# Flag hits in fp32, a buffer of its own for the last body's result rows, and the map of positions read in place by TensorE

## The chip, the cores and the metric

The kernel runs on one core of a Trainium2 chip. The metric is device time in microseconds (us), the median of a few executions. One further execution was profiled; all rows below come from it.

The engines are TensorE (PE in the rows; its weight loads are PEld), VectorE (DVE), ScalarE (ACT), GpSimd (POOL) and SyncE (SP). Each works through its own queue of instructions in order and waits on semaphores for the others.

## The reference

A graph of 100000 nodes with 48 features and 25000 edges, sorted by destination. Four layers follow each other; each sums messages over edges into nodes, adds the input and normalises:

```python
    def _L0_gnn_ref(x, edge_index, edge_weight):   # K = 10 steps
        deg_w = jax.ops.segment_sum(edge_weight, row, num_segments=N_NODES)
        norm = edge_weight / (deg_w[row] + 1e-10)
        def step(h, _):
            msg = jax.ops.segment_sum(norm[:, None] * h[col], row, num_segments=N_NODES)
            h_new = (1.0 - ALPHA) * msg + ALPHA * x
            return (h_new, None)
...
    x = _layernorm(x + _L0_gnn_ref(x, edge_index, edge_weight), axis=-1)
    x = _layernorm(x + _L1_gnn_ref(x, src, dst, edge_weight, L1_gnn_weight, L1_gnn_bias), axis=-1)
    x = _layernorm(x + _L2_gnn_ref(x, edge_index, L2_gnn_W, L2_gnn_b), axis=-1)
    x = _layernorm(x + _L3_gnn_ref(x, edge_index, edge_attr_40, edge_weight, node_type_119, node_vec, ...), axis=-1)
    return x
```

Layer 1 multiplies the sums by a weight matrix, layer 2 scales by degrees and applies a relu, and layer 3 gates each message by a small network of the edge's 40 attributes, by a table of node types and by a cosine of the distance, and normalises twice.

## The kernel before

**Tiling.** The edges are padded to 196 tiles of 128. Fourteen tiles are a chunk, two chunks (u = 0 and 1) are a body, and there are 7 bodies. In the sort at the start a group is half a chunk: 7 tiles, so 28 groups, with h = 0 and 1 taking turns with two sets of buffers.

**The first 730 us: sorting the edges.** Three loops over the 28 groups run on TensorE, VectorE and ScalarE. A histogram counts edges by key. Then the flag stage (functions `active`) marks the keys whose edges carry anything on: VectorE compares keys (L1339), TensorE looks the keys up in a table (`look_up`, L2053, 14 matmuls), VectorE picks the hits (`pick`, L1344) into `hit16`, TensorE sums them over the partitions (`column_sums`, L2069, 7 matmuls with the hits as weights), ScalarE copies the sums (L1050) and scales one-hot rows by them (L1056), and TensorE counts them (`count_edges`, L2044, 49 matmuls). On TensorE the order is sums of group g, look-up of group g + 1, count of group g. The rank stage (functions `ranks`) is alike, with `pick` writing an fp32 tile `hit`, and ends each group on VectorE with the group's places (`rank_index`, L1478).

Beside all this GpSimd runs its own queue. It fetches 14 x 14 tiles of node rows with indirect DMAs (function `at_nodes`, L767, 196 instructions, one for each tile), which need nothing of the sort. Then it takes each chunk, waits for the chunk's places from the rank stage, and scatters its 14 tiles into the sorted table (function `records`, L771, 196 instructions). The stages after the sort read that table.

**The middle.** Bodies of the steps and layers: GpSimd gathers rows, VectorE scales them, TensorE sums them within tiles (L2283), carries sums over tile borders (L2302, function `complete`), VectorE finishes. For `complete` ScalarE copies 128 columns of the table of positions `cont_m` into `cont_s` ahead of time (function `positions`, L1166), since the body's number is in a register. Of the seven bodies only those with edges that carry on are run in the passes; here there are two of them, called j = 0 and j = 1. The other five ("side" bodies, 10 chunks) run between passes, and their result rows are scattered by GpSimd from `side_a` and `side_b` (function `scatter_side`, L771) at the end.

**The end.** In layer 3 a chunk's result rows stand in `ob`, two chunks wide, until GpSimd has scattered them into `out` (function `final_rows`). Body j = 1 writes the same space as body j = 0. The guard is the copy of the row numbers into `oidx` (function `final_index`, L981): it comes after the scatters of body 0 have landed, and VectorE waits for it (`finish`, L1766) before it computes the chunk's result. GpSimd's queue at the end reads: gathers of bodies 0 and 1, scatters of side chunks 8 and 9, scatters of body 0, copy of row numbers, scatters of body 1.

Of the kernel before, what the change touches and what calls it, by code (L numbers as in the profile page):

```python
# [121 lines left out]
def build(nc, node_table, x_dense, x_turned, edge_table, index_cols, src_cols, edge_rows, cf_in, ch_in, w1, b1, w2t, b2,  # L122
          g1t, gb1, g2t, gb2, embt, adaptt, gamma, beta, out):
    with ExitStack() as ctx:
# [73 lines left out]
        hit16 = [arena16(17024 + b * GC, GC) for b in range(2)]  # L198
# [53 lines left out]
        cont_s = sb("cont_s", [SPLIT, 2, P], BF16)  # L252
# [10 lines left out]
        oidx = sb("oidx", [P, 2, CH], I32)  # L263
# [59 lines left out]
        s_aggt, s_conts = sems("s_aggt"), sems("s_conts")  # L323
# [437 lines left out]
        def _(pool):  # L761
# [222 lines left out]
            def final_rows(done):  # L984
                for u in range(2):
                    pool.wait_ge(s_out[u], done + before("body", LAYER3, 0, nb))
                    settled(pool)
                    for k in range(CH):
                        scatter(out, oidx[:, u, k:k + 1], NODES, ob[:, u, k, 0:F], s_final[u])

            gather_pass(LAYER3, 0)
            final_index(0, a0)
# [6 lines left out]
            final_rows(1)  # L999
            final_index(1, a0 + 1)  # L1000

            def more_final(j, b):
                pass_gathers(LAYER3, 0, j, b)
                final_rows(j)
                final_index(j, b)
            rest(pool, nb, a0, more_final)
            final_rows(nb)
# [5 lines left out]
        def _(act):  # L1013
# [147 lines left out]
            def positions(kind, s, j, b, u, first=False):  # L1161

                if not first:
                    act.wait_ge(s_agg[u], counted("body", kind, s, nb, j))
                    settled(act)
                nc.scalar.copy(cont_s[:, u, :], cont_m[:, bass.ds(b * (2 * P) + u * P, P)]).then_inc(s_conts[u], 1)  # L1166

# [22 lines left out]
            def first_body(i, first=False):  # L1190
                sums(FIRST, 0, i, i, 0, first)
                positions(FIRST, 0, i, i, 0, first)
                positions(FIRST, 0, i, i, 1, first)
# [17 lines left out]
            def plain_body(kind, s, j, b):  # L1211
                for u in range(2):
                    sums(kind, s, j, b, u)
                    positions(kind, s, j, b, u)
                    chunk_end(kind, s, j, u)
# [8 lines left out]
            def act_head(kind, s, j, b):  # L1224

                positions(kind, s, j, b, 0)
                positions(kind, s, j, b, 1)
                if kind not in THROUGH:
                    sums(kind, s, j, b, 0)
# [64 lines left out]
        def _(dve):  # L1294
# [75 lines left out]
            def active(i, first, last):  # L1370
                for u in range(2):
                    for h in range(2):
# [9 lines left out]
                        pick(h, hit16, s_dhit[h])  # L1382
# [364 lines left out]
            def finish(kind, s, j, b, u, first=False):  # L1747
# [17 lines left out]
                if kind == LAYER3:  # L1765
                    dve.wait_ge(s_oidx[u], j + 1)  # L1766
# [47 lines left out]
            def finish_norm(kind, s, j, b, u):  # L1814
# [3 lines left out]
                y, o, t1 = yb[:, u], ob[:, u, :, 0:F], lnb[:, 2]  # L1818
# [212 lines left out]
        def _(pe):  # L2031
# [58 lines left out]
            def active(i, first, last):  # L2090
                for u in range(2):
                    for h in range(2):
# [6 lines left out]
                        column_sums(h, hit16, cj[:, J_EARLIER:J_EARLIER + 1], s_sum[h])  # L2099
# [153 lines left out]
            def pe_body(kind, s, j, b, first=False, q=None):  # L2253
# [79 lines left out]

            peeled(pe, None, lambda i, first: pe_body(FIRST, 0, i, i, first))
# [70 lines left out]
```

## Time and profile before

| | us |
|---|---|
| median of 3 executions | 3082.86 |
| lowest, highest | 3081.05, 3087.47 |
| the profiled execution | 3060.29 |
| its span in the profile | 3058.7 |
| busy: PE 1984.5, DVE 1987.4, POOL 1808.2, ACT 820.0 | (65%, 65%, 59%, 27%) |

No engine is busy for more than 65% of the span, so the busy shares name no bound. What has to be read is which engine waits for which, stage by stage. In the rows below a timeline row has the start in us, the duration in us, the engine, the line, the operation with what it writes and reads, and in square brackets the idle time before it and what ended it.

### The profile page before, as it was taken

The numbers are of one execution on the slowest core, as the hardware profiler recorded it, in microseconds if no ns is written. First come the engines' busy times: TensorE is split into PE (matmuls) and PEld (weight loads), VectorE is DVE, ScalarE is ACT, GpSimd is POOL, SyncE is SP. The second block draws the span as 40 slices with busy tenths as digits, with TensorE's granted clock in tenths as the row PEclk, the third lists the DMA queues.
The fourth block names the chain that finished last, engine by engine and source line by source line (L and its number), as shares of the span: only waits on it lengthen the run. The fifth ranks groups of instructions, "written<-read, shape, count | busy, mean of one in ns | idle before, by whom it ended". The sixth has DMA issues, their size and how long they took to land.

```text
span 3058.7 us, 46753 instructions
## 1 busy us (share of the span) xinstructions
PE 1984.5 (65%) x14060; PEld 1643.8 (54%) x14060; DVE 1987.4 (65%) x4534; ACT 820.0 (27%) x1652; POOL 1808.2 (59%) x1744
## 2 busy tenths in 40 slices
PE   7897799941998743435878778777687674332211
PEld 6665577731777643334667667666576563322211
DVE  7898999920555577775776766777877775322303
ACT  7786333300111122222222222222222221101000
POOL 7798767877767740003473563653734627677774
PEclk9999899975999855555555555555555555555555
DMA  2342343425323244443444434435344432312100
GB/s 65 65 87 62 77 98 92 103 66 176 95 76 84 60 116 133 112 147 128 153 128 129 146 117 147 140 113 158 91 129 144 121 104 68 106 38 58 23 25 9
DMA packets 257235, 305.25 MB, mean 100 GB/s; under 512 B 152868, under 2 KB 192052, under 8 KB 256950
## 3 DMA queue, kind: packets, MB, share of 16 engines
q1 hardware_dynamic: 160358, 174.67, 20.0%
q10 hardware_dynamic: 44304, 77.63, 8.1%
q0 software_dynamic: 52416, 51.15, 8.0%
q8 instruction: 62, 1.02, 0.1%
q14 instruction: 95, 0.78, 0.1%
HBM read 181.03 MB, written 126.39 MB: 101 GB/s over the span
## 4 chain that ended last, share of the span: by engine, by line
DVE 26%; PE 21%; POOL 15%; issue 15%; ACT 6%; DMA 2%; DVEq 1%; POOLq 1%; SPq 0%; ACTq 0%
POOL out L771 5%; POOL d_sorted L771 5%; PE ps L2283 5%; PE ps L2250 2%; POOL mid L767 2%; POOL shared L767 2%; PE ps L2230 2%; PE ps L2169 2%; DVE lns L1639 2%; PE ps L2203 2%; PE ps L2271 2%; PE ps L2199 1%; PE ps L2174 1%; DVE lns L1633 1%; DVE cm L1743 1%
## 5 line engine op out<-in xcount | busy, mean ns | idle before, releaser
L767 POOL DMA_INDIRECT shared<-d_table,pidx x280 | 297.1, 1061 | 710.0 <-issue 413.7
L767 POOL DMA_INDIRECT shared<-in_node_table,idx x392 | 506.7, 1293 | 132.3 <-issue 120.3
L2283 PE MATMUL ps<-shared,same_s 128*128 128x48 f32 (+1 forms) x1792 | 408.3, 414 | 165.2 <-ACT same_s L1180 165.2
L2283 PEld LDWEIGHTS ps<-shared,same_s 128*128 128x128 f32 x1792 | 395.6, 331 | 179.9 <-issue 176.2
L767 POOL DMA_INDIRECT mid<-d_table,pidx x280 | 325.2, 1161 | 85.3 <-issue 85.3
L2273 PE MATMUL ps<-same,shared 128*48 (+3 forms) x1792 | 156.0, 220 | 265.0 <-DVE shared L1686 265.0
L2273 PEld LDWEIGHTS ps<-same,shared 128*48 128x48 f32 (+1 forms) x1792 | 150.7, 196 | 288.8 <-issue 288.5
L2044 PE MATMUL ps<-same 128*128 128x128 f16 x4116 | 251.2, 223 | 33.5 <-DVE same L1492 17.8
L2044 PEld LDWEIGHTS ps<-same 128*128 128x128 f16 x4116 | 241.2, 100 | 45.3 <-issue 45.2
L771 POOL DMA_INDIRECT d_sorted<-shared,idx x196 | 207.0, 1056 | 66.0 <-issue 52.1
L1333 DVE TENSOR_SCALAR same<-xt,early 128x896 f16<-128x896 f16 x588 | 230.4, 459 | 16.6 <-PE ps L2044 16.4
L2053 PE MATMUL ps<-same 128*128 128x512 f16 (+1 forms) x1176 | 234.0, 355 | 2.1 <-DVE same L1339 2.1
L2271 PE MATMUL ps<-same,shared 128*48 128x128 f32 (+1 forms) x504 | 98.7, 376 | 156.0 <-DVE shared L1686 127.0
L1025 ACT ACTIVATE same<-xt,early 128x128 f16<-128x128 f16 x588 | 180.6, 388 | 51.2 <-PE ps L2117 24.2
L2230 PEld LDWEIGHTS ps<-dots_r,xt 96*128 96x128 f32 x784 | 169.3, 331 | 44.0 <-issue 44.0
L2230 PE MATMUL ps<-dots_r,xt 96*128 96x8 f32 x784 | 171.8, 362 | 28.6 <-DMA xt<-in_x_turned 25.2
L1134 ACT ACTIVATE late<-late 128x672 f32<-128x672 f32 x74 | 56.4, 763 | 484.6 <-DVE late L1634 468.9
L2271 PEld LDWEIGHTS ps<-same,shared 128*48 128x48 f32 x504 | 83.1, 176 | 173.4 <-issue 170.3
L2053 PEld LDWEIGHTS ps<-same 128*128 128x128 f16 x1176 | 112.4, 98 | 104.8 <-issue 2.8
L2250 PE MATMUL ps<-early 84*128 84x336 f32 x224 | 133.4, 750 | 53.3 <-DVE late L1634 19.9
L1339 DVE TENSOR_SCALAR same<-same,cf 128x896 f16<-128x896 f16 x392 | 148.8, 446 | 0.0
L1220 ACT ACTIVATE late<-late 128x1344 f32<-128x1344 f32 x56 | 73.9, 1320 | 261.3 <-DVE late L1988 171.7
(317 smaller groups left out, 3828.1 us busy)
## 6 DMA issues: line engine op xcount, KB each, us to landing
same<-d_hilo SPq DMA_DIRECT2D x112, 224.0 KB, 3.7
d_table<-late SPq DMA_DIRECT2D x60, 343.0 KB, 2.3
late<-in_x_dense ACTq DMA_DIRECT2D x28, 672.0 KB, 4.3
xt<-in_x_turned ACTq DMA_DIRECT2D x28, 672.0 KB, 6.7
out<-late ACTq DMA_DIRECT2D x28, 672.0 KB
shared<-d_y SPq DMA_DIRECT2D x46, 336.0 KB
d_z<-late SPq DMA_DIRECT2D x46, 336.0 KB, 3.0
d_pref<-late SPq DMA_DIRECT2D x42, 343.0 KB
```

The lines of the kernel that those rows point to most:

```text
L767: pool.indirect_dma_start(dst, None, table, bass.IndirectOffsetOnAxis(ap=index, axis=0), bounds_check=rows - 1, oob_is_err=False).then_inc ...
L771: pool.indirect_dma_start(table, bass.IndirectOffsetOnAxis(ap=index, axis=0), src, None, bounds_check=rows - 1, oob_is_err=False).then_inc ...
L1025: ins = nc.scalar.activation(far16[h][:, k * P:(k + 1) * P], iota, ACT.Abs, bias=lo_n[:, at])
L1333: ins = v.tensor_scalar(ohh[h][:, k * BINS:(k + 1) * BINS], iota, hi_c[:, bass.ds(first_tile + k, 1)], None, ALU.is_equal)
L1339: ins = v.tensor_scalar(oht[h][:, b * GC:(b + 1) * GC], hi_b[h], cf[:, K_PART + b:K_PART + b + 1], None, ALU.is_equal)
L2044: ins = mm(ps[:, b * P:(b + 1) * P], ohh[h][:, k * BINS + b * P:k * BINS + (b + 1) * P], ohl[h][:, k * P:(k + 1) * P], start=False, stop=( ...
L2053: ins = mm(ps[:, (2 + 2 * h) * 512 + at:(2 + 2 * h) * 512 + at + w], tab[:, b * P:(b + 1) * P], oht[h][:, b * GC + at:b * GC + at + w], st ...
L2230: ins = mm(bank(2, 2 * DOTS, P, k * 2 * DOTS), xt[0:2 * F, k * P:(k + 1) * P], dots_r[:], start=True, stop=True)
L2250: ins = mm(bank(2 + 2 * w + half, GR * F), coef_t[:, w, :], bd[:, half * GR * F:(half + 1) * GR * F], start=True, stop=True)
L2271: ins = mm(ps[0:width, (k % GR) * P:(k % GR + 1) * P], msg, same[:, bass.ds(at, P)], start=True, stop=True)
L2273: ins = mm(bank(0, 1, width, u * CH + k), msg, same[:, bass.ds(at + (P - 1), 1)], start=True, stop=True)
L2283: mm(dst, same_s[:, k * P:(k + 1) * P], msg_f[:, u, k * width:(k + 1) * width], start=(k % GR == 0), stop=False)
```

## The change

Three edits.

First, in the flag stage `pick` writes into the fp32 tile `hit` instead of the fp16 tile `hit16`, and `column_sums` loads it as fp32 weights, against an fp32 column of ones.

Second, the last body of layer 3 (j = 1) writes its result rows into `side_a`, whose first four chunks have been scattered long before, instead of `ob`. Both copies of row numbers are made at once, ahead of layer 3's gathers, into four slots instead of two. For j = 1 VectorE waits for the scatters of the first four side chunks instead of for the copy of row numbers, and GpSimd issues the scatters of body 1 right behind those of body 0.

Third, `cont_s`, its copies on ScalarE and its semaphores go. TensorE addresses `cont_m` by a register, and waits once, before its first body, until that table is complete.

```diff
@@ flag stage
-        hit16 = [arena16(17024 + b * GC, GC) for b in range(2)]
...
-                        pick(h, hit16, s_dhit[h])
+                        pick(h, hit, s_dhit[h])
...
-                        column_sums(h, hit16, cj[:, J_EARLIER:J_EARLIER + 1], s_sum[h])
+                        column_sums(h, hit, cf[:, K_ONE:K_ONE + 1], s_sum[h])
@@ the last body's rows
-        oidx = sb("oidx", [P, 2, CH], I32)
+        oidx = sb("oidx", [P, 4, CH], I32)
...
+        def result(kind, j, u):
+
+            return side_a[:, u] if kind == LAYER3 and isinstance(j, int) and j == 1 else ob[:, u, :, 0:F]
...
+            def final_slot(j, u):
+
+                return 2 + u if isinstance(j, int) and j == 1 else u
+
             def final_index(j, b):
                 for u in range(2):
-                    if not (isinstance(j, int) and j == 0):
+                    if not isinstance(j, int):
                         pool.wait_ge(s_final[u], j * SCAT_ALL)
                     settled(pool)
-                    pool.tensor_copy(oidx[:, u, :], out_i[:, chunk_cols(b, u)]).then_inc(s_oidx[u], 1)
+                    pool.tensor_copy(oidx[:, final_slot(j, u), :], out_i[:, chunk_cols(b, u)]).then_inc(s_oidx[u], 1)
                     pool.wait_ge(s_oidx[u], j + 1)
...
             gather_pass(LAYER3, 0)
-            final_index(0, a0)
+            for j in range(2):
+                final_index(j, a0 + j)
             pass_gathers(LAYER3, 0, 0, a0)
             pass_gathers(LAYER3, 0, 1, a0 + 1)
             settled(pool)
             for c in range(8, SIDE_CHUNKS):
                 scatter_side(c)
             pool.wait_ge(s_sidescat, SIDE_CHUNKS * SCAT_ALL)
-            final_rows(1)
-            final_index(1, a0 + 1)
+            for j in range(2):
+                final_rows(j)
...
-            final_rows(nb)
...
-                if kind == LAYER3:
+                if kind == LAYER3 and isinstance(j, int) and j == 1:
+                    dve.wait_ge(s_sidescat, 4 * SCAT_ALL)
+                elif kind == LAYER3:
                     dve.wait_ge(s_oidx[u], j + 1)
...
-                y, o, t1 = yb[:, u], ob[:, u, :, 0:F], lnb[:, 2]
+                y, o, t1 = yb[:, u], result(kind, j, u), lnb[:, 2]
@@ the map of positions
-        cont_s = sb("cont_s", [SPLIT, 2, P], BF16)
...
-                nc.scalar.copy(cont_s[:, u, :], cont_m[:, bass.ds(b * (2 * P) + u * P, P)]).then_inc(s_conts[u], 1)
...
                     pe.wait_ge(s_cm[u], m + 1)
-                    pe.wait_ge(s_conts[u], m + 1)
                     settled(pe)
                     for half in range(2):
-                        ins = mm(bank(4 + 2 * u + half, GR * width), cont_s[:, u, :],
+                        ins = mm(bank(4 + 2 * u + half, GR * width), cont_m[:, bass.ds(b * (2 * P) + u * P, P)],
...
+            pe.wait_ge(s_cont, CHUNKS)
+            settled(pe)
```

On TensorE the flag stage keeps its order. Before, two groups of it read:

```order
L2069 MATMUL ps<-xt,same 128x1 x7
L2053 MATMUL ps<-same 128x512 x7
L2053 MATMUL ps<-same 128x384 x7
L2044 MATMUL ps<-same 128x128 x49
L2069 MATMUL ps<-xt,same 128x1 x7
L2053 MATMUL ps<-same 128x512 x7
```

and in the changed kernel, on TensorE at the same place (three lines higher in the file; `xt` holds the fp16 constants, `cf` the fp32 ones):

```order
L2066 MATMUL ps<-cf,same 128x1 x7
L2050 MATMUL ps<-same 128x512 x7
L2050 MATMUL ps<-same 128x384 x7
L2041 MATMUL ps<-same 128x128 x49
L2066 MATMUL ps<-cf,same 128x1 x7
L2050 MATMUL ps<-same 128x512 x7
```

Nothing moved; the seven sums between a count and the next look-up read fp32 operands.

On GpSimd, from layer 3's first instructions to its last scatter (for two bodies in the pass), the queue before reads:

```order
L981 COPY oidx<-out_i 128x14
L981 REGISTER_ALU
L981 COPY oidx<-out_i 128x14
L767 DMA shared<-d_y,pidx 128x48 x28
L443 ISA
L767 DMA mid<-d_y,pidx 128x48 x28
L771 DMA out<-early,out_i 100352x48 x28
L986 REGISTER_ALU
L771 DMA out<-late,oidx 100352x48 x28
L981 REGISTER_ALU
L981 COPY oidx<-out_i 128x14
```

and in the changed kernel, on GpSimd at the same place:

```order
L987 COPY oidx<-out_i 128x14
L987 REGISTER_ALU
L987 COPY oidx<-out_i 128x14
L769 DMA shared<-d_y,pidx 128x48 x28
L445 ISA
L769 DMA mid<-d_y,pidx 128x48 x28
L773 DMA out<-early,out_i 100352x48 x28
L992 REGISTER_ALU
L773 DMA out<-late,oidx 100352x48 x28
L992 REGISTER_ALU
L773 DMA out<-late,oidx 100352x48 x28
```

Four copies now stand ahead of the gathers, where two did, and no copy is left between the scatters of the two bodies.

## Rows read from the trace of the kernel before

**Rows 1.** The chain that ended last, share by line, from 0 to 760 us

```profile
by line: issue 20.2%; POOL d_sorted L771 19.1%; POOL shared L767 1.2%; DMA shared<-in_edge_table 0.9%; DMA shared<-in_node_table,idx 0.8%; POOL shared L811 0.7%; POOL shared L809 0.7%; DMA shared<-d_sorted 0.6%; POOLq L771 0.5%; POOL idx L8
```

**Rows 2.** Timeline of GpSimd: last fetch of node rows, first scatter

```profile
399.21 1.14 POOL L767 DMA_INDIRECT shared<-in_node_table,idx  x1 [0.30 <-issue]
...
415.43 2.55 POOL L771 DMA_INDIRECT d_sorted<-shared,idx  x1 [0.96 <-POOL idx L822]
```

**Rows 3.** Timeline of VectorE: the places of the first chunk are complete

```profile
367.75 0.17 DVE L1478 SCALAR_TENSOR_TENSOR early<-rank_i 128x7 int32<-128x7 int32 x1
```

**Rows 4.** Timeline of the flag stage, one group: TensorE and VectorE

```profile
193.37 1.13 DVE L1344 SCALAR_TENSOR_TENSOR same<-same,cf,ps 128x896 f16<-128x896 f16 x1
...
194.74 0.31 PE L2069 MATMUL ps<-xt,same 128*128 128x1 f16 x7 [0.42 <-DVE same L1344]
...
194.92 2.81 PE L2053 MATMUL ps<-same 128*128 128x512 f16 x14
...
197.63 2.90 PE L2044 MATMUL ps<-same 128*128 128x128 f16 x49
199.50 1.13 DVE L1344 SCALAR_TENSOR_TENSOR same<-same,cf,ps 128x896 f16<-128x896 f16 x1
...
200.78 0.31 PE L2069 MATMUL ps<-xt,same 128*128 128x1 f16 x7 [0.25 <-DVE same L1344]
```

**Rows 5.** Timeline of the rank stage: the same operations with fp32 hits

```profile
505.39 1.62 PE L2069 MATMUL ps<-cf,same 128*128 128x1 f32 x14
...
506.87 2.90 PE L2044 MATMUL ps<-same 128*128 128x128 f16 x49
...
509.44 1.14 DVE L1344 SCALAR_TENSOR_TENSOR same<-same,cf,ps 128x896 f32<-128x896 f16 x1
```

**Rows 6.** Stretches, fetches L767 alone: stretch, us, busy (count), clock, DMA, GB/s

```profile
117.00:153.90 36.90, 26.92 (x24) 0.97 0.51 106
153.90:283.30 129.40, 116.26 (x21) 1.00 0.39 81
283.30:400.40 117.10, 86.45 (x77) 0.83 0.29 69
```

**Rows 7.** Timeline at the flag stage's end: one fetch and VectorE's last comparisons

```profile
279.76 3.29 POOL L767 DMA_INDIRECT shared<-in_node_table,idx  x1 [0.30 <-issue]
280.31 2.61 DVE L1333 TENSOR_SCALAR same<-xt,early 128x896 f16<-128x896 f16 x7
```

**Rows 8.** Stretches, all GpSimd instructions: records in and after the rank stage, body-1 gathers

```profile
415.00:645.50 230.50, 183.38 (x190) 0.99 0.43 94
645.50:727.70 82.20, 63.88 (x72) 0.50 0.22 56
2872.40:2914.10 41.70, 33.14 (x28) 0.50 0.19 48
```

**Rows 9.** Timeline of GpSimd ahead of layer 3's gathers

```profile
2833.16 0.19 POOL L981 COPY oidx<-out_i 128x14 int32 x1 [0.23 <-POOL oidx L981]
```

**Rows 10.** Timeline of the last 140 us: what body 1 waits for, and the scatters

```profile
2918.20 0.74 PE L2302 MATMUL ps<-cm,cont_s 42*128 42x336 bf16 x2
...
2986.81 0.98 POOL L771 DMA_INDIRECT out<-late,oidx  x1 [0.30 <-issue]
...
2988.36 0.86 DVE L1810 TENSOR_TENSOR late<-ps,rtot 128x672 f32<-128x672 f32 x1 [72.36 <-POOL oidx L981]
...
3003.76 0.99 POOL L771 DMA_INDIRECT out<-late,oidx  x1 [14.38 <-DVE late L1647]
...
3020.71 1.67 POOL L771 DMA_INDIRECT out<-late,oidx  x1 [0.30 <-issue]
...
3030.11 0.98 POOL L771 DMA_INDIRECT out<-late,oidx  x1 [7.74 <-DVE late L1647]
```

**Rows 11.** By source line: the copies L1166; register operations of TensorE's weight loads

```profile
L1166 ACT COPY cont_s<-cont_m x82: 292/293/299, 1062.3 to 3003.1; 42x128 bf16 x60, 42x128 bf16<-42x128 bf16 x22
...
L2273 PEldq FUSED_REGOPS  x728: 46/46/79, 1102.2 to 3006.5; - x182
```

More of the change, by code:

```diff
@@ L322, in build @@
         s_out, s_outw, s_yo, s_zw = sems("s_out"), sems("s_outw"), sems("s_yo"), sems("s_zw")
-        s_aggt, s_conts = sems("s_aggt"), sems("s_conts")
+        s_aggt = sems("s_aggt")
         ln_chunk = (sem("s_cen"), sem("s_sq"), sem("s_var"), sem("s_sd"), lnb, lns)
@@ L974, in _, with final_rows @@
                 scatter_side(c)
+            def final_slot(j, u):
+                return 2 + u if isinstance(j, int) and j == 1 else u
             def final_index(j, b):
                 for u in range(2):
-                    if not (isinstance(j, int) and j == 0):
+                    if not isinstance(j, int):
                         pool.wait_ge(s_final[u], j * SCAT_ALL)
                     settled(pool)
-                    pool.tensor_copy(oidx[:, u, :], out_i[:, chunk_cols(b, u)]).then_inc(s_oidx[u], 1)
+                    pool.tensor_copy(oidx[:, final_slot(j, u), :], out_i[:, chunk_cols(b, u)]).then_inc(s_oidx[u], 1)
                     pool.wait_ge(s_oidx[u], j + 1)
-            def final_rows(done):
+            def final_rows(j):
                 for u in range(2):
-                    pool.wait_ge(s_out[u], done + before("body", LAYER3, 0, nb))
+                    pool.wait_ge(s_out[u], j + (before("body", LAYER3, 0, nb) + 1))
                     settled(pool)
                     for k in range(CH):
-                        scatter(out, oidx[:, u, k:k + 1], NODES, ob[:, u, k, 0:F], s_final[u])
+                        at = final_slot(j, u)
+                        scatter(out, oidx[:, at, k:k + 1], NODES, result(LAYER3, j, u)[:, k, :], s_final[u])
             gather_pass(LAYER3, 0)
-            final_index(0, a0)
+            for j in range(2):
+                final_index(j, a0 + j)
             pass_gathers(LAYER3, 0, 0, a0)
@@ L998, in _ @@
             pool.wait_ge(s_sidescat, SIDE_CHUNKS * SCAT_ALL)
-            final_rows(1)
-            final_index(1, a0 + 1)
+            for j in range(2):
+                final_rows(j)
             def more_final(j, b):
+                final_index(j, b)
                 pass_gathers(LAYER3, 0, j, b)
                 final_rows(j)
-                final_index(j, b)
             rest(pool, nb, a0, more_final)
-            final_rows(nb)
             for u in range(2):
@@ L1159, in load_pair @@
                 act.dma_start(xt[0:2 * F, :], x_turned[:, q * (CH * P):(q + 1) * (CH * P)]).then_inc(s_ux, 16)
[L1161 to L1165, printed above, removed]
-                nc.scalar.copy(cont_s[:, u, :], cont_m[:, bass.ds(b * (2 * P) + u * P, P)]).then_inc(s_conts[u], 1)
             def sums(kind, s, j, b, u, first=False):
@@ L1191, in first_body @@
                 sums(FIRST, 0, i, i, 0, first)
-                positions(FIRST, 0, i, i, 0, first)
-                positions(FIRST, 0, i, i, 1, first)
                 for w in range(2):
@@ L1213, in plain_body @@
                     sums(kind, s, j, b, u)
-                    positions(kind, s, j, b, u)
                     chunk_end(kind, s, j, u)
@@ L1224, in act_head @@
             def act_head(kind, s, j, b):
-                positions(kind, s, j, b, 0)
-                positions(kind, s, j, b, 1)
                 if kind not in THROUGH:
```

## The prediction

> **What bounds the kernel now.** No engine is busy for more than two thirds of the span, so I read the chain of waits first, over two stretches, and then the timelines of what it names. In the first 760 us the chain is GpSimd's queue: scatters of sorted records, fetches of node rows and the issue gaps between them [rows 1]. The rank stage makes its first chunk of places ready at 367.9 us [rows 3], but GpSimd still fetches node rows until 400.4 and scatters its first record at 415.4 [rows 2]. So the sort on TensorE and VectorE has 47.5 us of slack, and what counts up to 730 us is how fast GpSimd gets through its fetches. At the other end GpSimd has all its work queued, but stands still twice for VectorE's results of the last body, which themselves waited 72 us for a buffer [rows 10].
>
> **Edit 1, flag hits in fp32: the flag stage.** One group takes 6.13 us, from one pick to the next (199.50 - 193.37), and TensorE idles 0.25 to 0.42 us of it [rows 4]. With fp16 hits the look-up starts 0.18 us after the sums (194.92 - 194.74); in the rank stage, with fp32 hits, the count starts 1.48 us after the sums [rows 5]. So the sums hold TensorE 1.30 us longer, and the idle time doesn't cover that. TensorE's cycle becomes 1.48 (the sums) + 2.71 (start of the look-up to start of the count, 197.63 - 194.92) + 2.90 (the count) = 7.09 us [rows 4, 5], less an overlap of about 0.1 at the modelled ends: I take 7.0. That is 0.87 us more, for 27 steps between 28 groups 23.5 us: the flag stage ends 23.5 us later, and so does the first chunk of places, at 391.4. GpSimd wants it at 414, so all of this lies in the slack. If that cover were gone it would cost the whole 23.5.
>
> **What the slower flag stage does to GpSimd.** From 117.0 to 153.9 us GpSimd issued 24 fetches in 36.9 us, 1.54 us each. From 153.9 to the end of the flag stage it issued 21 in 129.4 us, one per group [rows 6]. The last of that kind began at 279.76 and ended at 283.05, 0.13 us after VectorE's last comparisons ended at 282.92 and left it idle [rows 7]. VectorE's queue in this stage has no gap: pick and 14 comparisons follow each other. I read it so: once a fetch is caught, it is let through only in the pick's 1.13 us, and the next one is caught again at the same place in the cycle. With fp32 sums TensorE is the bound, VectorE waits about 0.87 us before each pick, and the open window grows from 1.13 to 2.0 us. Three outcomes, with 98 of the 196 fetches left at 153.9: the 21, and 77 that took 117.1 us afterwards, 1.52 us each [rows 6]:
> (a) The catch doesn't last, as in the first 37 us. The fetches are done by 153.9 + 98 x 1.54 = 304.8, and GpSimd then waits for the places: 391.4 + 1.3 (copy of places, start) = 392.7 instead of 415.4, a gain of 22.7 us.
> (b) The catch recurs in each group, but the window of 2.0 us lets two through: 22 groups of 7.0 us bring 44, 54 are left at 306.8, done at 388.9: a gain of 11.5.
> (c) Still one in a group: 76 are left, done at 422.3, a loss of 22.
> The scatters of records run slower beside the rank stage, 1.213 us an instruction against 1.142 afterwards [rows 8]. The rank stage lasts 23.5 us longer beside them: 23.5 x 6% = 1.4 us lost in each case. So (a) is -21.3, (b) -10.1, (c) +23.4.
>
> For fetches beside such comparisons the Trainium skill has a rule (SBUF — State Buffer, "SBUF: two separate sides"): VectorE in a two-port mode and GpSimd share a pair of ports as an exclusive lock, and GpSimd is then blocked until VectorE's instruction ends. The end of the last caught fetch agrees with it; the 24 unhindered fetches beside the same instructions do not [rows 6, 7]. Taken strictly, so that each comparison locks, the rule gives outcome (b): only the window counts.
>
> **Edit 2, the last body.** Body 1's sums are complete at 2918.9, but VectorE starts at 2988.36, when the row numbers are copied. GpSimd ended the scatters of body 0 at 2987.79 and next issued at 3003.76, and again stood 7.74 us before 3030.11 [rows 10]. With rows of its own VectorE starts at about 2919.2 and needs the same 41 us (2988.4 to 3029.2), so it is done by 2961, 27 us before GpSimd gets there. Both gaps shrink to the 0.30 between any two scatters: 3003.76 - 2987.79 - 0.30 = 15.7, and 7.4. A scatter of 1.67 and one of 1.19 us beside that work return to 0.98: 0.9. Together -24.0. Against it: two more copies of row numbers on GpSimd's path before the gathers, 0.19 us and 0.23 idle each [rows 9]: +0.8. And VectorE's 41 us now run beside scatters that are on the path: body 0's work cost the 28 gathers beside it 41.7 - 28 x 1.30 = 5.3 us [rows 8], body 1's second chunk cost 14 scatters 0.9; between 1.8 and 5.3 I take 3.5. Edit 2 sums to -24.0 + 0.8 + 3.5 = -19.7 (-21.4 to -17.9). Late is then nothing but GpSimd's own pace.
>
> **Edit 3, positions by register.** 82 copies of 0.29 us leave ScalarE, 24 us in all [rows 11], but none of them stands on the chain, and no engine's wait ends on one; the copy of same-key blocks behind them is the later condition. TensorE gains a register operation of 0.05 to 0.08 us before `complete`, as before its other register-addressed loads [rows 11]; its sequencer runs ahead of the array, so it hides. The wait for a complete table comes long after it. I take 0; the bounds are 82 x 0.08 = +6.6 and, if a copy in each of the 41 bodies were on the path, 41 x 0.29 = -12; nearest to the rows is 0, and I keep -2 to +2.
>
> **The sum.** Against the profiled execution, 3060.3: (a) gives -21.3 - 19.7 = 3019.3. The median is 22.6 us above that execution. Either that is a plain difference between executions, then (a) is 3042. Or the other executions had fetches caught in the whole flag stage, 117 to 283 (6 instead of 24 in the first 37 us, 18 x 1.52 = 27 us): then (a) ends that too, at 3019 to 3024. Both fit; I put the forecast between, **3031**.
>
> **The rivals.**
> Outcome (b), the skill's rule: 3060.3 - 10.1 - 19.7 = 3030.5, on the median up to 3053. For it: the caught fetches repeated in step for 129 us. Against: the same neighbours let 24 pass.
> Edit 1 changes nothing for GpSimd (the catch is another thing, a transfer for instance): 3060.3 + 1.4 - 19.7 = 3042 on the profiled execution, up to 3065 on the median: edit 2, and the 1.4 us of the longer rank stage.
> Outcome (c): 3060.3 + 23.4 - 19.7 = 3064.0, on the median 3087, within 0.2% of before. Against: a fetch takes 1.0 us and the window is 2.0.
> **Slower than before:** fetches are caught from the first group on, one in each group of 7.0 us. 74 are issued by 117, 27 more by 306.8, 95 left take until 451: 51 us later, +1.4 - 19.7 = +33, 3093 to 3115. The point from which it decides: edit 2's 19.7 is eaten when fewer than 122 fetches are issued by the end of the flag stage (119 were in the shorter stage before).
> Edit 2 doesn't do what it says, since the writes of the scatters are the bound: against it the 28 scatters of body 0 went at an even 1.29 us.
>
> **How the numbers follow.** (a) 0.55, (b) 0.20, edit 1 neutral 0.10, edit 2 without its gain 0.04, (c) 0.07, caught from the start 0.04. The range leaves out (c), the slower case and the upper end of the case without edit 2: 3015 (lower reading, upper gain of both edits) to 3066. A measurement of this kernel tells 0.2%, 6 us, from no change. Faster: all but the last two, 0.89; same 0.07; slower 0.04.
>
> **What would show it.** In the flag stage: sums of 1.62 us a group in place of 0.31, about 7.0 us from pick to pick, the pick waiting for the look-up, and fetches of 1.0 to 2 us instead of 5.8. The last fetch well before 390, the first scatter of records near 393, waiting for the places. At the end: 56 scatters in a row at 1.29 us or a little more, VectorE's last result some 60 us before the last scatter, and no idle time of GpSimd over 1 us. ScalarE's total 24 us lower, with nothing moved by it. Wrong would be: a first scatter of records at 415 or later, or a gap before body 1's scatters.

## The result, and the profile after

| | us |
|---|---|
| before, median of 4 executions | 3081.95 (3080.74 to 3087.47) |
| changed kernel, median of 4 executions | 3029.20 (3026.60 to 3030.35) |
| ratio, with 95% interval | 0.9824 (0.9807 to 0.9841) |
| profiled execution of before / of the changed kernel | 3060.29 / 3028.54 |
| their spans in the profile | 3058.7 / 3027.0 |

The ratio and its interval, here and below, leave out executions more than 1.5% above the fastest of their kernel; the medians leave out none. The change saves 52.8 us on the medians, and 31.7 us between the two profiled executions. The forecast was 3031, 1.8 us above the median. Why the two differences are so unlike each other is the first thing that the experiments had to settle.

The chain of waits of the changed kernel, 0 to 760 us, share by line, as [rows 1]:

```profile
by line: PE ps L2041 21.9%; PE ps L2050 12.5%; issue 10.8%; DVE same L1334 9.1%; DVE same L1328 6.3%; PE ps L2066 6.0%; DVE same L1441 5.9%; POOL d_sorted L773 3.9%; DVE same L1339 3.3%; DMA same<-d_hilo 1.4%; POOL shared L769 1.2%; ACT sam
```

GpSimd's scatters and issue gaps led it before. Now it is the sort itself: counts and look-ups on TensorE, comparisons on VectorE.

Stretches of the changed kernel, fetches L769 alone, as [rows 6] (stretch, us, busy and count, clock, DMA share, GB/s), and GpSimd's and VectorE's timelines where fetches end and scatters begin, as [rows 2, 3]:

```profile
117.00:153.90 36.90, 27.09 (x25) 0.93 0.47 101
153.90:307.80 153.90, 106.64 (x98) 1.00 0.46 97
```

```profile
298.94 1.15 POOL L769 DMA_INDIRECT shared<-in_node_table,idx  x1 [0.30 <-issue]
...
394.05 0.20 POOL L824 COPY idx<-early 128x14 int32<-128x14 int32 x1 [86.21 <-DVE early L1473]
395.21 1.24 POOL L773 DMA_INDIRECT d_sorted<-shared,idx  x1 [0.96 <-POOL idx L824]
```

The 98 fetches of the second stretch ran at 1.09 us each inside the flag stage, none longer than 1.9 us, and the last one ended at 300.1 instead of 400.4. From 307.84 on GpSimd stood 86.21 us for the places of the first chunk. Before, the places lay ready 47.5 us before GpSimd took them; now GpSimd is early and the sort sets the start.

One group of the flag stage in the changed kernel, TensorE and VectorE, as [rows 4]:

```profile
199.04 1.67 PE L2066 MATMUL ps<-cf,same 128*128 128x1 f32 x14
200.58 2.81 PE L2050 MATMUL ps<-same 128*128 128x512 f16 x14
203.29 2.90 PE L2041 MATMUL ps<-same 128*128 128x128 f16 x49
```

```profile
196.45 1.15 DVE L1339 SCALAR_TENSOR_TENSOR same<-same,cf,ps 128x896 f32<-128x896 f16 x1 [0.72 <-PE ps L2050]
197.52 2.77 DVE L1328 TENSOR_SCALAR same<-xt,early 128x896 f16<-128x896 f16 x7
200.21 2.61 DVE L1334 TENSOR_SCALAR same<-same,cf 128x896 f16<-128x896 f16 x7
203.43 1.15 DVE L1339 SCALAR_TENSOR_TENSOR same<-same,cf,ps 128x896 f32<-128x896 f16 x1 [0.61 <-PE ps L2050]
```

The sums take 1.67 us in place of 0.31, a group takes 203.43 - 196.45 = 6.98 us in place of 6.13, TensorE has no idle time left and VectorE waits 0.6 to 0.7 us ahead of each pick.

The end of the changed kernel, as [rows 9, 10]: the copies of row numbers (four of them, at 2818.61, 2819.07, 2819.49 and 2819.92), body 1's first operation on VectorE, one of its later ones with a scatter beside it, and the first and the last scatter of the two bodies.

```profile
2819.07 0.19 POOL L987 COPY oidx<-out_i 128x14 int32 x1 [0.23 <-POOL oidx L987]
...
2906.25 0.86 DVE L1807 TENSOR_TENSOR late<-ps,rtot 128x672 f32<-128x672 f32 x1 [3.47 <-DMA out<-early,out_i]
...
2938.53 0.86 DVE L1642 TENSOR_TENSOR late<-late,lns 128x672 f32<-128x672 f32 x1
2938.57 1.69 POOL L773 DMA_INDIRECT out<-early,out_i  x1 [0.30 <-issue]
...
2944.14 0.98 POOL L773 DMA_INDIRECT out<-late,oidx  x1 [2.10 <-DMA out<-early,out_i]
...
3015.17 0.98 POOL L773 DMA_INDIRECT out<-late,oidx  x1 [0.30 <-issue]
```

Stretches, GpSimd's instructions: first the scatters of the last side rows in the kernel before, then in the changed kernel the same and the 56 scatters of both bodies:

```profile
2914.20:2952.10 37.90, 27.55 (x29) 0.50 0.07 17
```

```profile
2901.00:2944.10 43.10, 32.80 (x28) 0.50 0.06 15
2944.00:3016.30 72.30, 55.27 (x56) 0.50 0.06 16
```

Body 1's work on VectorE starts at 2906.25 and ends at 2947.10 (its last operation, 0.86 us from 2946.24), 69 us before the last scatter ends; in the kernel before it started at 2988.36 [rows 10]. The two gaps are gone, and 56 scatters follow each other at 1.29 us. The side scatters, beside which that work now runs, became 5.2 us slower as a whole, the one at 2938.57 among them with 1.69 us in place of 0.98.

### The profile page after: what moved, and what is told of

Read it like the earlier page. It is cut to its first block, busy times and chain, and to the rows that moved or that the text cites. A ratio compares the mean times of both kernels' runs of the same rounds, so it can differ in the third digit from the quotient of the medians.

```text
span 3027.0 us, 47028 instructions
## 1 busy us (share of the span) xinstructions
PE 2025.3 (67%) x14256; PEld 1685.3 (56%) x14256; DVE 1993.4 (66%) x4534; ACT 802.7 (27%) x1570; POOL 1720.2 (57%) x1744
## 4 chain that ended last, share of the span: by engine, by line
DVE 34%; PE 31%; issue 13%; POOL 12%; ACT 6%; DMA 3%; DVEq 1%; POOLq 0%; SPq 0%; ACTq 0%
POOL out L773 6%; PE ps L2041 5%; PE ps L2280 4%; PE ps L2050 3%; PE ps L2247 2%; POOL mid L769 2%; DVE same L1334 2%; POOL shared L769 2%; PE ps L2227 2%; PE ps L2200 2%; PE ps L2166 2%; DVE same L1328 2%; PE ps L2268 2%; DVE lns L1634 2%; PE ps L2196 2%
## 5 line engine op out<-in xcount | busy, mean ns | idle before, releaser
L769 POOL DMA_INDIRECT shared<-d_table,pidx x280 | 300.1, 1072 | 697.3 <-issue 406.9
L769 POOL DMA_INDIRECT shared<-in_node_table,idx x392 | 410.8, 1048 | 132.4 <-issue 120.6
L769 POOL DMA_INDIRECT mid<-d_table,pidx x280 | 326.7, 1167 | 85.3 <-issue 85.3
L1328 DVE TENSOR_SCALAR same<-xt,early 128x896 f16<-128x896 f16 x588 | 223.0, 450 | 16.1 <-PE ps L2041 15.9
L1032 ACT ACTIVATE same<-xt,early 128x128 f16<-128x128 f16 x588 | 180.6, 387 | 51.9 <-PE ps L2114 25.1
L1334 DVE TENSOR_SCALAR same<-same,cf 128x896 f16<-128x896 f16 x392 | 160.0, 477 | 0.0
```

Source lines behind the costliest of these rows:

```text
L769: pool.indirect_dma_start(dst, None, table, bass.IndirectOffsetOnAxis(ap=index, axis=0), bounds_check=rows - 1, oob_is_err=False).then_inc ...
L1032: ins = nc.scalar.activation(far16[h][:, k * P:(k + 1) * P], iota, ACT.Abs, bias=lo_n[:, at])
L1328: ins = v.tensor_scalar(ohh[h][:, k * BINS:(k + 1) * BINS], iota, hi_c[:, bass.ds(first_tile + k, 1)], None, ALU.is_equal)
L1334: ins = v.tensor_scalar(oht[h][:, b * GC:(b + 1) * GC], hi_b[h], cf[:, K_PART + b:K_PART + b + 1], None, ALU.is_equal)
```

## The experiments

Each kernel was measured beside the kernel before in one of three sets of measurements. Executions of the kernel before spread widely (3029.66 to 3096.40 in the first set, 25 executions), so the text goes by medians of all executions of a set. They were 3079.3 for the kernel before in the first set, 3083.0 in the second (13 executions) and 3063.4 in the third (13). The table has the ratios beside them, and the first scatter of a record in the profiled execution.

| kernel (set) | executions | median | before minus it | ratio, 95% interval | first scatter |
|---|---|---|---|---|---|
| `e1_flags` (1) | 4 | 3044.0 | 35.3 | 0.9887 (0.9823 to 0.9951) | 395.0 |
| `e2_last` (1) | 10 | 3057.4 | 21.9 | 0.9944 (0.9910 to 0.9978) | 409.4 |
| `e3_pos` (1) | 10 | 3086.5 | -7.2 | 1.0096 (1.0050 to 1.0141) | 422.9 |
| `v2_fp16` (1) | 10 | 3058.6 | 20.7 | 0.9996 (0.9947 to 1.0046) | 413.4 |
| `x1_fp16_long` (2) | 2 | 3021.7 | 61.4 | 0.9787 (0.9747 to 0.9827) | 389.8 |
| `x2_fill` (2) | 8 | 3089.2 | -6.2 | 1.0016 (0.9994 to 1.0038) | 466.3 |
| `x3_break` (2) | 4 | 3000.05 | 83.0 | 0.9725 (0.9691 to 0.9759) | 370.2 |
| `r1_before` (2) | 1 | 3080.5 | | | 439.6 |
| `x4_across` (3) | 2 | 2998.3 | 65.1 | 0.9829 (0.9655 to 1.0003) | 368.7 |
| `x5_pick` (3) | 2 | 3005.2 | 58.2 | 0.9852 (0.9666 to 1.0038) | 369.9 |
| `x6_copies` (3) | 4 | 3004.2 | 59.2 | 0.9852 (0.9733 to 0.9972) | 369.8 |
| `r2_after` (3) | 10 | 3025.6 | 37.8 | 0.9896 (0.9861 to 0.9932) | 395.1 |

The two columns disagree in the first and third sets, where before spread most (`v2_fp16` by its ratio is not told from before). What a single edit did is therefore read from the profiles first, and the differences of medians are rough.

**The edits one by one.**

Edit 1 alone, `e1_flags`:

```diff
-                        pick(h, hit16, s_dhit[h])
+                        pick(h, hit, s_dhit[h])
...
-                        column_sums(h, hit16, cj[:, J_EARLIER:J_EARLIER + 1], s_sum[h])
+                        column_sums(h, hit, cf[:, K_ONE:K_ONE + 1], s_sum[h])
```

> The kernel before with edit 1 alone: fp32 flag hits and fp32 column sums. Theory A (the gap on VectorE frees GpSimd's fetches, and in most executions of the kernel before the fetches are caught over the whole flag stage, not from 154 us on as in the profiled one): flag groups 6.97 us apart instead of 6.13, no fetch over 1.9 us, fetches done at 300, first scatter of a record at 395 instead of 415 in the profile of before, records done at about 710; the median 3082 - 36 = 3046. Rival B (the catch of the profiled execution is the usual one, and the 22 us between its time and the median of before lie elsewhere): 3082 - 18 = 3064. Rival C (fp32 hits only lengthen the stage, the gain is edit 2's): 3082 or more.

Measured: 3044.0 (4 executions, 3032.0 to 3049.7), 35.3 below before. Groups 6.97 us apart, no fetch over 1.9 us, first scatter of a record at 395.00, records done at 709.8. Theory A.

Edit 2 alone, `e2_last`: the second block of the diff of the change, with the copies into `cont_s` kept.

> The kernel before with edit 2 alone: own space and indices for the second body's rows of the last layer, all index copies ahead of the gathers. Theory: the three gaps of GpSimd in the tail (15.7, 7.4 and 0.9 us) go, the two chunks' scatters run back to back, and VectorE's work beside them lengthens the scatters of the side rows by 5.3 us as it does in the profile with all three edits; 3082 - 17.5 = 3064, the flag stage unchanged with fetches of 5.83 us. Rival (the tail gains only because the flags do, by another order of arrival): 3075 or more.

Measured: 3057.4 (10 executions, 3030.8 to 3076.6), 21.9 below before and 7 below what theory gave. The end has the shape of the changed kernel: from the start of the last side scatters to the end of the span 126.1 us, against 144.5 before. In the flag stage 18 fetches took 5.8 us each, from 163 us on.

Edit 3 alone, `e3_pos`:

```diff
-                 ins = mm(bank(4 + 2 * u + half, GR * width), cont_s[:, u, :],
+                 ins = mm(bank(4 + 2 * u + half, GR * width), cont_m[:, bass.ds(b * (2 * P) + u * P, P)],
```

> The kernel before with edit 3 alone: TensorE reads the map of positions out of its table by register, ScalarE's copies fall away. Theory: the copies lie in ScalarE's idle time and TensorE's register operations (46 to 79 ns each) on its queue ahead of a wait; within 4 us of before, 3078 to 3086. Rival: the 21 us that the profiles of flag stage and tail leave open between the medians are edit 3's, 3082 - 21 = 3061.

Measured: 3086.5 (10 executions, 3073.2 to 3103.3), 7.2 above before, just outside what was expected. In its profile the fetches are caught from 144.8 us on and the first scatter stands at 422.9, 7.5 us later than in the first profile of before. Nothing of that belongs to an edit in the bodies, so edit 3 had to be measured where the fetches run free (below).

The changed kernel without edit 1, `v2_fp16`: the first diff above, reversed.

> The changed kernel with fp16 flag hits again (edits 2 and 3 without 1). Theory A: fetches of 5.83 us one per flag group are back, at latest from some point of the flag stage on; median 3029 + 36 = 3065; if the profiled execution is caught late it shows about 3043 to 3047. Rival C (edit 1 gives nothing): 3029 or less. The flag groups are 6.13 us apart in both.

Measured: 3058.6 (10 executions, 3041.8 to 3073.0), 20.7 below before of the same set, and 29.4 above the changed kernel's 3029.2 in the result above (36 expected). Its profile has fetches of 5.83 us from 163 us on and the first scatter at 413.4. On the medians the effects of the single edits add up to -35.3 - 21.9 + 7.2 = -50.0, beside -52.8 for all three. That is no close agreement: the third set gives -37.8 for all three, and the medians of before differ by 20 us between sets.

**The kernel before once more**, `r1_before`, no edit. The question was where the 22 us between the profiled execution of before and its median lie.

> The kernel before once more, for its profile. Theory A: the point from which the fetches are caught differs by execution (154 us in the first profile; 160, 160 and 145 in three profiles with fp16 hits), and moves the first scatter of a record with it between 409 and 423 us; the rest of a spread of 20 us and more between executions arises in the steps, 1400 to 2500 us. Rival: caught from 119 us on, first scatter past 430.

Measured: 3080.5. Here the rival came closer. The timeline of its GpSimd, and stretches of the fetches as in [rows 6]:

```profile
124.91 1.09 POOL L767 DMA_INDIRECT shared<-in_node_table,idx  x1 [0.30 <-issue]
126.31 4.04 POOL L767 DMA_INDIRECT shared<-in_node_table,idx  x1 [0.30 <-issue]
130.66 5.83 POOL L767 DMA_INDIRECT shared<-in_node_table,idx  x1 [0.30 <-issue]
...
439.58 1.06 POOL L771 DMA_INDIRECT d_sorted<-shared,idx  x1 [0.96 <-POOL idx L822]
```

```profile
117.00:153.90 36.90, 32.28 (x11) 0.99 0.46 93
153.90:283.30 129.40, 111.45 (x22) 1.00 0.38 79
```

The catch began at 126.3 instead of 153.9; 11 fetches instead of 24 went out in the first 37 us. The first scatter came 24.2 us later (439.58 against 415.43 in [rows 2]), and the execution ended 20.2 us later in its span. Its 3080.5 lies near the medians of the first two sets, so it stands for a usual execution better than the first profile does, and the first one lost some 20 us less to the catch. This is one further profile. The change removes the whole difference: with fp32 hits the first scatter stands at 395.2, 395.1 and 395.0 in three profiles (changed kernel twice, `e1_flags`), against 409.4 to 439.6 in five with fp16 hits.

The other end of the spread fits too. Without any held fetch the first scatter of the kernel before would follow the places, at 367.9 + 1.3 = 369.2, 46.2 us earlier than in its first profile: an estimate of 3060.3 - 46.2 = 3014. Its fastest execution on record took 3013.18. It was not profiled, so that it was such an execution is not shown.

What is left of the spread lies in the middle of the kernel. From the second pass of fetches to the first scatter of results the 14 profiles of 12 kernels, this study's and the two above, take 1866 to 1887 us, with no order by edit. What makes that difference is not shown.

**What frees the fetches: fp32, or VectorE's idle moment?** `x1_fp16_long` is the changed kernel with fp16 hits and issues the sums eight times, so that TensorE, not a type, makes VectorE wait; the repeats compute nothing new.

```diff
+                for _ in range(8):
+                    for k in range(GR):
+                        ins = mm(bank(6 + h, 1, P, k), hits[h][:, k * P:(k + 1) * P], one, start=True, stop=True)
```

> The changed kernel with fp16 hits, the column sums of a flag group issued eight times over (56 matmuls instead of 7; the repeats compute nothing new), so that TensorE is held longer per group but nothing is fp32. Theory A (it is the idle moment of VectorE in each group that lets GpSimd's fetches through, whatever makes it): VectorE waits 0.5 us or more for the look-up in each group, the groups are 6.7 to 8 us apart, no fetch over 1.9 us, fetches done at about 300, as with fp32. Rival (the fp32 output of the pick or the fp32 weight loads free them): fetches of 5.8 us or longer, one per group, fetches done at 390 or later.

Measured: groups 6.84 us apart, fetches done at 302.6, first scatter at 389.8, 3021.7 (2 executions). Theory A, with one miss: one fetch was held, and it shows how. GpSimd, then VectorE, in its timeline:

```profile
238.05 2.82 POOL L770 DMA_INDIRECT shared<-in_node_table,idx  x1 [0.87 <-POOL idx L780]
241.18 1.00 POOL L770 DMA_INDIRECT shared<-in_node_table,idx  x1 [0.31 <-issue]
```

```profile
238.13 2.62 DVE L1335 TENSOR_SCALAR same<-same,cf 128x896 f16<-128x896 f16 x7
241.37 1.15 DVE L1340 SCALAR_TENSOR_TENSOR same<-same,cf,ps 128x896 f16<-128x896 f16 x1 [0.61 <-PE ps L2051]
```

The held fetch, the one at 238.05, ended at 240.87, 0.12 us after VectorE's comparisons ended at 240.75. The next began at 241.18, was through at 242.18, before the comparisons began again at 242.44, and no chain started. In the kernel before the comparisons begin 1.06 us after the start of a pick, and the fetch that follows a held one is issued 0.50 us after that start (157.06 against 156.56 in its timeline), so it runs into them.

That alone doesn't hold it. In the kernel before a fetch issued 0.50 us after a pick also ran into the comparisons, and passed in 1.12 us. GpSimd, then VectorE:

```profile
138.66 1.12 POOL L767 DMA_INDIRECT shared<-in_node_table,idx  x1 [0.30 <-issue]
```

```profile
138.16 1.13 DVE L1344 SCALAR_TENSOR_TENSOR same<-same,cf,ps 128x896 f16<-128x896 f16 x1
139.22 2.62 DVE L1333 TENSOR_SCALAR same<-xt,early 128x896 f16<-128x896 f16 x7
```

So the length of the open window doesn't settle which fetch is held. The difference between the two is that the fetch at 157.06 stands behind a held one. Why that should matter isn't shown.

`x2_fill` does the opposite: fp32 hits as in the changed kernel, and VectorE's wait filled with three comparisons more, whose results nobody reads.

```diff
+                for k in range(3):
+                    v.tensor_scalar(spare[h][:, k * BINS:(k + 1) * BINS], iota, cf[:, K_PART:K_PART + 1], None, ALU.is_equal)
                 one_hots_across(h, s_oht[h])
```

> The changed kernel (fp32 hits) with three more comparisons 128x896 fp16 per flag group on VectorE, whose results nobody reads; they fill VectorE's wait of 0.6 to 0.9 us. Theory A: groups about 7.2 us apart, VectorE without idle time, fetches caught again, one per group, each 6.9 us, from some point of the flag stage; fetches done after 385 and the first scatter of a record at 425 to 440. Rival (fp32 itself frees them): no fetch over 1.9 us, fetches done at 300, scatters from 402.

Measured: 3089.2 (8 executions, 3086.7 to 3094.9). GpSimd and VectorE in its timeline, and the stretches of the fetches:

```profile
236.96 6.90 POOL L770 DMA_INDIRECT shared<-in_node_table,idx  x1 [0.31 <-issue]
244.17 6.91 POOL L770 DMA_INDIRECT shared<-in_node_table,idx  x1 [0.30 <-issue]
```

```profile
235.68 1.14 DVE L1340 SCALAR_TENSOR_TENSOR same<-same,cf,ps 128x896 f32<-128x896 f16 x1
236.74 2.62 DVE L1329 TENSOR_SCALAR same<-xt,early 128x896 f16<-128x896 f16 x7
239.28 1.17 DVE L1365 TENSOR_SCALAR same<-xt,cf 128x896 f16<-128x896 f16 x3
240.37 2.62 DVE L1335 TENSOR_SCALAR same<-same,cf 128x896 f16<-128x896 f16 x7
242.90 1.14 DVE L1340 SCALAR_TENSOR_TENSOR same<-same,cf,ps 128x896 f32<-128x896 f16 x1
```

```profile
117.00:153.90 36.90, 31.35 (x14) 0.91 0.39 82
153.90:283.30 129.40, 116.38 (x18) 1.00 0.35 73
```

One fetch per group again, 6.9 us each, with fp32 hits. fp32 frees nothing by itself. The catch began at 132 us, so the first scatter came at 466.3, 26 us later than I had set it. The median is 6 us above that of the kernel before, in spite of edit 2; the ratio doesn't tell the two apart.

**Does it take idle time at all?** `x3_break` has fp16 hits again and two tiny memsets per group on VectorE, in place of a wait.

```diff
+                v.memset(spare[h][:, 0:1], 0.0)
                 one_hots_across(h, s_oht[h])
...
                         dve.wait_ge(s_dlook[h], n + 1)
+                        v.memset(spare[h][:, 1:2], 0.0)
```

> The changed kernel with fp16 hits and two VectorE memsets 128x1 per flag group, one ahead of the comparisons across, one ahead of the pick, in place of the wait. Theory A with one addition (a short instruction of another kind is enough of a break): groups 6.25 us apart, no fetch over 1.9 us, fetches done at 300, then the rank stage bounds: flag stage done at 287, first scatter of a record at 371 to 375, 20 us ahead of the changed kernel's 395; the median 3029 - 20 = 3009. Rival (a memset is no break; VectorE must stand idle): fetches of 5.8 us or of 3 us as before, first scatter at 400 or later, the median at 3050 to 3065.

Measured: 3000.05 (4 executions, 2996.5 to 3007.5), ratio to before 0.9725 (0.9691 to 0.9759). Groups 6.26 us apart on the mean (6.15 to 6.38), no fetch over 1.9 us while the flag stage ran. GpSimd's start on the records:

```profile
369.05 0.20 POOL L826 COPY idx<-early 128x14 int32<-128x14 int32 x1 [59.75 <-DVE early L1477]
370.21 1.25 POOL L775 DMA_INDIRECT d_sorted<-shared,idx  x1 [0.96 <-POOL idx L826]
```

25 us earlier than in the changed kernel: most of what the fp32 sums cost per group is saved, and the fetches are free all the same. Theory A with its addition held; the median came 9 us below the 3009 expected.

Then each memset alone, `x4_across` (the first) and `x5_pick` (the second).

> As the kernel with fp16 hits and two memsets per flag group, but with the first of them alone, between the comparisons for the counts and those across (groups then 6.19 us apart). Theory B (one break in the middle of the 5.1 us of comparisons keeps a fetch from being held to the next pick): fetches at most 3 us, done before 320, first scatter of a record at 370 and the median near 3000, as with both. Rival (it was the memset at the pick that did it): fetches of 5.8 us, done after 385, first scatter at 400 or later, 3040 or more.

> As the kernel with fp16 hits and two memsets per flag group, but with the second of them alone, between the comparisons across and the pick. Theory B (the pick is a break by itself, since each held fetch ends with its start; a second one beside it adds nothing): fetches of 5.8 us one per group, first scatter at 400 or later, 3040 or more. Rival (any additional short instruction shifts VectorE's queue enough): no fetch over 3 us, first scatter at 370, 3000.

Measured: `x4_across` 2998.3 (2 executions), first scatter at 368.7, groups 6.17 us apart on the mean. `x5_pick` 2996.8 and 3013.7, first scatter at 369.9, groups 6.26 us apart on the mean. The profiled one is the slower, with 1886.8 us in the middle of the kernel, the most of all profiles; the other has no profile. Both are free of held fetches until VectorE is past the flags. Stretches of the fetches, `x4_across` and then `x5_pick`:

```profile
153.90:283.30 129.40, 94.76 (x85) 1.00 0.49 104
```

```profile
153.90:283.30 129.40, 94.44 (x85) 1.00 0.48 104
```

So theory B fell with `x5_pick`: a memset beside the pick, which is a break already, does as well as one in the middle. And theory A is too narrow. Here is VectorE's timeline in `x4_across`:

```profile
202.75 0.43 DVE L1336 TENSOR_SCALAR same<-same,cf 128x896 f16<-128x896 f16 x1
202.76 0.06 DVE L1365 MEMSET same<- 128x1 f16 x1
203.11 2.26 DVE L1336 TENSOR_SCALAR same<-same,cf 128x896 f16<-128x896 f16 x6
205.29 1.14 DVE L1341 SCALAR_TENSOR_TENSOR same<-same,cf,ps 128x896 f16<-128x896 f16 x1
```

VectorE is never idle, and the next comparison starts 0.36 us after the last, as without the memset. This group is 12 ns longer than in the kernel before, and a group on the mean 0.03 us (6.167 against 6.135), and yet 85 fetches passed where 21 did. An idle moment suffices but isn't needed. Why one 128x1 memset prevents the catch stays open, as does what starts it: no run varied the moment at which a fetch begins against the comparisons.

The traces add one thing to this. The single comparisons of an unbroken row start 0.3625 us apart. In all 14 profiles, the 426 fetches of the flag stage that were not held (none over 1.3 us) and lay wholly inside such a row ended 0.21 to 0.25 us after the start of a comparison, none at another point of the 0.3625; their lengths, 1.00 to 1.27 us, follow from where they began. So free fetches too end in step with the single comparisons, about 0.15 us after the end of one (a comparison's record lasts 0.436 us). A held one lets these points pass. The moment at which a fetch begins within a comparison doesn't tell the two kinds apart: in the seven profiles with a held fetch beside the comparisons, the first to be held began 0.06 to 0.30 us after the start of a comparison, and free ones began there too.

**Edit 3 on quiet ground**, `x6_copies`: `x3_break` with edit 3 undone.

> The kernel with fp16 hits and both memsets, with edit 3 undone: ScalarE copies the map of positions again, TensorE waits for the copies. With the fetches free in every execution, the spread that they made is gone. Theory: edit 3 is worth nothing, 3000 +- 3. Rival (the medians of the kernel with edit 3 alone, 3086.5 beside 3079.3, show a real cost of reading by register): 2993.

Measured: 3004.2 (4 executions, 2998.6 to 3007.7) against 3000.05 (2996.5 to 3007.5), spans 2996.9 and 2995.1. The copies are back in ScalarE's lines, with ScalarE waiting for VectorE ahead of them as for its other work:

```profile
L1176 ACT COPY cont_s<-cont_m 42x128 bf16 x60 | 15.5, 295 | 44.7 <-DVE late L2013 44.6
```

The median lies 1 us outside the expected 3000 +- 3, away from the rival's 2993. Edit 3 is worth between nothing and 4 us, and 4 executions each don't tell these apart.

**The changed kernel once more**, `r2_after`, in the set of the single memsets.

> The changed kernel once more, beside the others of this call. Theory: no fetch over 1.9 us again, first scatter of a record at 395 within 1 us, 3029 within 5 us, since nothing is left that could be caught differently.

Measured: 3025.6 (10 executions, 3015.8 to 3030.9), first scatter at 395.07. Ten executions spread over 15 us, where the 13 of before in the same set spread over 68 (3013.18 to 3080.86). The median of before was 37.8 us above it in this set, and that of `x4_across` 27 us below it. Fp16 hits with one or two memsets per group, and edits 2 and 3, are the best versions that were run; the medians of these three kernels, 2998 to 3005, aren't told apart.

## Why the prediction was right

**What bounds the kernel.** That GpSimd's fetches, not the sort, held the first scatter is confirmed. Where they are freed, the 24.5 us by which the flag stage grew come out of the slack of 47.5. They are not free of cost, though: without them the start comes 25 us earlier still (`x3_break`).

**Edit 1, the flag stage.** Forecast 7.0 us a group, measured 6.97. The sum of TensorE's three starts, with the fp32 sums from the rank stage [rows 4, 5], held.

**Edit 1, the fetches.** Outcome (a) came: fetches done at 300.1 (forecast 304.8), first scatter at 395.2 (forecast 392.7), a gain of 20.2 us instead of 22.7. The places came 25.9 us later instead of 23.5: before, the last step of the flag stage took 4.3 us and not 6.13, so it grew by more than the others, and the stretch up to the places grew by 1.4 us. The longer rank stage beside the scatters took 2.4 us instead of 1.4: the records ended at 727.7 and 709.9, 17.8 us apart. The reading behind (a) was that a held fetch goes through when VectorE leaves the comparisons, and that the next is held because the open window is too short. That an idle moment frees the fetches is shown by `x1_fp16_long`, and that filling it brings the catch back by `x2_fill`. Wrong in it was that the window alone counts: `x4_across` has no window more than the kernel before, and in the kernel before itself a fetch at 138.66 ran out of the window into the comparisons and passed.

Outcome (b), to which the prediction tied the rule of the Trainium skill (SBUF — State Buffer, "SBUF: two separate sides"), did not come: 98 fetches passed beside the comparisons, 1.09 us each. That a held one goes when VectorE's work ends agrees with the page, 0.12 us after in `x1_fp16_long`. The prediction read the rule as a block until the next pick. The free fetches end in step with single comparisons, so a rule that holds for each comparison by itself is not refuted by the runs; what they refute is that a fetch can pass only at the pick.

**Edit 2.** Forecast -24.0 for the gaps, measured from the first scatter of body 0 to the end of the span 106.6 - 82.9 = -23.7. The two copies more cost 0.9 us (forecast 0.8). The term that was mis-sized is VectorE's 41 us beside scatters: forecast 3.5, between 1.8 and 5.3; measured 43.1 - 37.9 = 5.2. It cost what body 0's work had cost the gathers beside it [rows 8], the upper bound (5.3), and I had gone to the middle without a row that asked for it. `e2_last` shows the same end in a kernel with this edit alone. Together -17.6 instead of -19.7.

**Edit 3.** Forecast 0, -2 to +2; by `x6_copies` its removal is not told from 0, and in `e3_pos` the difference of +7.2 has later fetches in it, so it prices nothing.

**The sum.** Between the profiled executions: -17.8 - 17.6 = -35.4, and 3.7 us given back in the middle, where executions vary by 20 us: -31.7. Against the median: the second of the two readings that I gave holds, in which other executions have their fetches caught longer and (a) ends that too. `r1_before` bears it out, as far as one profile can: from 747.0 to 709.9 for the end of the records, 37.1 us, and 17.6 at the end of the kernel, 54.7 together. The spans of the two differ by 3078.9 - 3027.0 = 51.9, and the medians by 52.8.

The mechanism was right, and the closeness of the number is in part luck. The half-way value 3031 between the two readings was a compromise. It lies near the truth because both edits came out smaller by 5.6 us together and the middle was 3.7 us longer: 3028.5 instead of 3019.3. The right reading alone would have given 3019 to 3024. The forecast also took 6 us for what a measurement can tell; the medians of the kernel before in three sets differ by 20 us, so that holds for kernels with free fetches at best.

**The rivals.** The slower one, fetches caught from the start, did not occur in the changed kernel, but `x2_fill` comes close to it, with the catch from 132 us on and groups of 7.22 us: 3089.2, where the rival's price had been 3093 to 3115. The deciding point agrees: at 307 us, near the end of its flag stage, 108 fetches were out, fewer than the 122 that the forecast named.

## What to carry to other kernels

When short GpSimd DMAs beside an unbroken row of VectorE comparisons take exactly one period of VectorE's loop each, look at the sequence on VectorE, not at the transfers; one tiny instruction of another kind in the loop cost 0.03 us a group in the mean of `x4_across` (0.12 in `x5_pick`) and brought the end of the fetches from between 396 and 426 us to 304. When a profiled execution and the median of the kernel differ by 20 us, take a second profile before pricing anything against either. And price work that moves beside GpSimd's transfers at what such work costs where it already runs beside them.

## What was not expected of the hardware

- The same two instructions side by side have two regimes. Fetches beside 128x896 fp16 comparisons take 1.0 to 1.3 us, ending in step with the single comparisons, until one is held; from then on each takes the loop's period less 0.30 us (5.83 of 6.13, 6.92 of 7.22). The second regime started at 126, 145, 154, 160 and 160 us in the five profiles of kernels with fp16 hits, seven sums a group and no memset.
- With a memset of 128x1 once or twice per group no fetch was held in the flag stage, in four profiles and three placements, with VectorE as busy as before.
- Where the catch begins moves the first scatter by 30 us between five profiles with fp16 hits (409.4 to 439.6), where three with fp32 hits agree within 0.2 us. The spread between executions follows this only in part: the kernel before ranged over 67, 23 and 68 us in the three sets, kernels without a chain of held fetches over 2 to 18, but `x2_fill`, with one, over 8.
